# A graph network on eight cores: GpSimd makes the edge term of the heads' bias, and the mask comes two steps later

**Profiler page.** How to read it: one execution, slowest core, us unless ns; L and a number is a source line. 1 busy time by engine, 2 the same in 40 slices (tenths; PEclk the granted TensorE clock), 3 DMA queues, 4 the chain that set the end, 5 groups by cost and what they waited for, 6 DMA issues and landing times.

```text
span 469.2 us, 9742 instructions; the slowest of 8 cores (467.2 to 469.2 us)
## 1 busy us (share of the span) xinstructions
PE 437.1 (93%) x3792; PEld 386.1 (82%) x3792; DVE 358.6 (76%) x742; ACT 274.2 (58%) x472; POOL 164.2 (35%) x271
## 2 busy tenths in 40 slices
PE   7887999999999999999999999999989999899993
PEld 7675778788788778798989988899988999879983
DVE  5768999998998977966766786677856778567873
ACT  2328899889888887537173654533533546335461
POOL 2120531022022100130002766157770488604886
PEclk9999999999999999999999999999999999999998
DMA  7599400110129210522063404200000000000011
GB/s 210 139 221 190 118 29 19 47 46 3 46 67 249 58 37 7 174 90 89 2 167 92 121 16 76 60 1 1 0 1 0 2 2 1 0 1 2 23 34 35
DMA packets 18829, 29.08 MB, mean 62 GB/s; under 512 B 3544, under 2 KB 13152, under 8 KB 18784
## 3 DMA queue, kind: packets, MB, share of 16 engines
q1 hardware_dynamic: 18768, 28.46, 23.3%
q10 hardware_dynamic: 16, 0.00, 0.0%
HBM read 21.11 MB, written 1.05 MB: 47 GB/s over the span
## 4 chain that ended last, share of the span: by engine, by line
PE 62%; DVE 14%; ACT 10%; POOL 6%; issue 4%; DMA 3%; SPq 0%; POOLq 0%; DVEq 0%; ACTq 0%
PE heads_ps_t L1585 7%; PE heads_ps_o L1599 6%; PE heads_ps_s L1559 4%; PE att_ps_o L381 4%; PE att_ps_t L458 4%; PE att_ps_o L382 4%; PE att_ps_o L383 4%; DVE heads_score L1673 3%; PE att_ps_s L381 3%; PE att_ps_s L383 3%; PE att_ps_s L382 3%; ACT heads_prob L1496 2%; DMA q_stack<-mask 1%; DVE dir_y L909 1%; ACT heads_probT L1502 1%
## 5 line engine op out<-in xcount | busy, mean ns | idle before, releaser
L1673 DVE CUSTOM_DVE_ANT_0 heads_score<-heads_ps_s,bias_bias 128x1024 f32<-128x1024 f32 x64 | 77.8, 1216 | 10.4 <-PE heads_ps_s L1559 10.4
L1496 ACT ACTIVATE heads_prob<-heads_score,heads_row_min 128x1024 f32<-128x1024 f32 x64 | 73.5, 1148 | 20.2 <-DVE heads_row_min L1673 18.8
L1585 PEld LDWEIGHTS heads_ps_t<-ident,heads_prob 128*128 128x128 f32 x512 | 57.9, 140 | 23.0 <-ACT heads_prob L1496 10.7
L1585 PE MATMUL heads_ps_t<-ident,heads_prob 128*128 128x128 f32 x512 | 68.3, 276 | 7.5 <-DVE heads_attT_lo L1693 2.5
L381 PE MATMUL att_ps_o<-v_hi,att_prob_hi 128*128 128x258 f32 x192 | 56.3, 293 | 3.8 <-DVE att_y L568 2.1
L350 ACT ACTIVATE att_prob<-att_ps_t 128x512 f32<-128x512 f32 x48 | 26.1, 596 | 55.8 <-PE att_ps_t L458 55.8
L1005 POOL TENSOR_TENSOR bias_bias<-bias_bias,bias_edges 128x1024 f32<-128x1024 f32 x8 | 19.2, 2395 | 111.2 <-DVE bias_bias L991 111.2
L280 POOL TENSOR_TENSOR att_prob_lo<-att_prob,att_prob_hi 128x256 fp32r<-128x256 f32 x48 | 34.8, 747 | 57.3 <-ACT att_prob_hi L355 57.3
L382 PE MATMUL att_ps_o<-v_lo,att_prob_hi 128*128 128x258 f32 x192 | 54.2, 282 | 0.0
L383 PE MATMUL att_ps_o<-v_hi,att_prob_lo 128*128 128x258 f32 x192 | 54.1, 282 | 0.0
L1559 PE MATMUL heads_ps_s<-k_stack,q_stack 96*128 96x512 f32 x128 | 44.9, 433 | 3.2 <-DMA q_stack<-mask 1.6
(11 more groups left out here) (325 smaller groups left out, 1132.6 us busy)
## 6 DMA issues: line engine op xcount, KB each, us to landing
bias_bias<-adj SPq DMA_DIRECT2D x8, 512.0 KB, 3.9
mask<-adj SPq DMA_DIRECT2D x4, 1024.0 KB, 6.6
dir_adj_sb<-adj_turned SPq DMA_DIRECT2D x8, 512.0 KB, 4.0
k_stack<-mask SPq DMA_DIRECT2D x12, 256.0 KB, 5.9
q_stack<-mask SPq DMA_DIRECT2D x6, 384.0 KB, 7.2
mask<-L_gnn_w SPq DMA_DIRECT2D x2, 1024.0 KB, 9.4
x_a<-x SPq DMA_DIRECT2D x4, 256.0 KB, 4.5
out<-x_a SPq DMA_DIRECT2D x8, 128.0 KB, 1.7
```

The costliest lines, as they stand in the source:

```text
L1496: act.activation(prob[n % 2][:], score[n % 3][:], ACT.Exp, bias=row_min[n % 3][:], scale=-1.0, accum_out=sums[g % 3][:, h:h + 1]).then_inc ...
L1585: mm = pe.transpose(bank("turn", n, k)[:, c * P:(c + 1) * P], prob[n % 2][:, at:at + P], ident[:])
L1673: dve.tensor_tensor_reduce(score[n % 3][:], ps_s[n % 2][:], bias.bias[g % 2][:], 1.0, 3.0e38, ALU.add, ALU.min, row_min[n % 3][:]).then_in ...
```

**Starting point.**

- time, median of 3 runs: 471.29 us (471.13 to 471.68)
- profiled execution: its own time, span of its slowest core: 470.93 us, 469.2 us
- busy over the span: PE, DVE, ACT, POOL: 437.1, 358.6, 274.2, 164.2 us
- busy in the 30 us from 100 to 130 us: PE, DVE, ACT, POOL: 28.65, 28.00, 26.85, 2.40 us
- squares by ScalarE, over the heads stage: 16 of 622 ns (median)
- granted TensorE clock from 40 to 280 us: 1.00

**Computes.**

```python
nx = _ln(x, ln1_g, ln1_b)
q, k, v = heads(nx @ wq + bq), heads(nx @ wk + bk), heads(nx @ wv + bv)
adjf = adj.astype(float32)
bias = where(adj > 0, 0.1 * adj * adjf, -inf)       # edge_attr is adj too; one bias for all heads
scores = einsum('bhqd,bhkd->bhqk', q, k) / sqrt(32) + bias
out = einsum('bhqk,bhkd->bhqd', softmax(scores), v)
x1 = x + (out @ wo + bo)
```

**Patch.** The squares leave ScalarE. GpSimd makes the edges of a whole tile in two passes, a scaling of the integers by the square root of 0.1 and a product of the result with itself, in its own list just before it makes that tile's bias. VectorE's mask waits for this instead, and moves from step `h = 2` to step `h = 4` of the tile before.

```diff
+    def make_edges(self, pool, g):
+        adj, edges = self.bias[g % 2][:].bitcast(I32), self.edges[g % 2][:]
+        pool.wait_ge(self.adj_in[g % 2], 16 * (g // 2 + 1))
+        pool.tensor_scalar(edges, adj, EDGE ** 0.5, 1.0, ALU.mult, ALU.mult).then_inc(self.edge_part, 1)
+        pool.wait_ge(self.edge_part, g + 1)
+        pool.tensor_tensor(edges, edges, edges, ALU.mult).then_inc(self.edge_made, 1)

     def make_mask(self, dve, g):
-        dve.wait_ge(self.edge_made, 2 * g + 2)
+        dve.wait_ge(self.edge_made, g + 1)
...
-    def make_edges(self, act, g, part):
-        act.wait_ge(self.adj_in[g % 2], 16 * (g // 2 + 1))
-        if g >= 2:
-            act.wait_ge(self.bias_made, g - 1)
-        half = slice(part * self.N // 2, (part + 1) * self.N // 2)
-        act.activation(self.edges[g % 2][:, half], self.bias[g % 2][:, half].bitcast(I32), ACT.Square, scale=EDGE ** 0.5)\
-           .then_inc(self.edge_made, 1)
...
+            bias.make_edges(pool, 0)
             bias.make_bias(pool, 0)
...
-                if tile == ("Q", 1, 0):
-                    for part in range(2):
-                        bias.make_edges(act, 0, part)
...
+            bias.make_edges(pool, 1)
             bias.make_bias(pool, 1)
...
+            bias.make_edges(pool, 2)
             bias.make_bias(pool, 2)
...
             for g in range(3, T):
+                bias.make_edges(pool, g)
                 bias.make_bias(pool, g)
...
-                if h in (1, 2) and g < T - 1:
-                    bias.make_edges(act, g + 1, h - 1)
...
-                if h == 2 and g < T - 1:
+                if h == 4 and g < T - 1:
                     bias.make_mask(dve, g + 1)
```

More of the change, by code:

```diff
@@ L980, in __init__ @@
         self.adj_in = [nc.alloc_semaphore(name=f"{tag}_adj_in{j}") for j in range(2)]
-        self.mask_made, self.edge_made, self.bias_made = (
-            nc.alloc_semaphore(name=f"{tag}_{n}") for n in ("mask_made", "edge_made", "bias_made"))
+        self.mask_made, self.edge_part, self.edge_made, self.bias_made = (
+            nc.alloc_semaphore(name=f"{tag}_{n}") for n in ("mask_made", "edge_part", "edge_made", "bias_made"))
     def load(self, sp, g):
         sp.dma_start(self.bias[g % 2][:].bitcast(I32), self.adj_t[g]).then_inc(self.adj_in[g % 2], 16)
+    def make_edges(self, pool, g):
[4 more added lines that the diff above has]
+        pool.tensor_tensor(edges, edges, edges, ALU.mult).then_inc(self.edge_made, 1)
     def make_mask(self, dve, g):
-        dve.wait_ge(self.edge_made, 2 * g + 2)
+        dve.wait_ge(self.edge_made, g + 1)
         dve.tensor_scalar(self.bias[g % 2][:], self.bias[g % 2][:].bitcast(I32), 0.0, BIG, ALU.is_le, ALU.mult).then_inc(self.mask_made, 1)
-    def make_edges(self, act, g, part):
-        act.wait_ge(self.adj_in[g % 2], 16 * (g // 2 + 1))
-        if g >= 2:
-            act.wait_ge(self.bias_made, g - 1)
-        half = slice(part * self.N // 2, (part + 1) * self.N // 2)
-        act.activation(self.edges[g % 2][:, half], self.bias[g % 2][:, half].bitcast(I32), ACT.Square, scale=EDGE ** 0.5)\
-           .then_inc(self.edge_made, 1)
     def make_bias(self, pool, g):
```

**Outcome.** Slower: a run takes 1.1% more time than it did.

The changed kernel took 477.22 us in the median (476.50 to 478.92, 10 runs), beside 471.88 us (471.10 to 473.68, 10 runs) for the kernel before: a ratio of 1.011, 95% interval 1.0092 to 1.0127. It is slower by about 5.3 us. The direction was forecast; the size was not: 2.8 us were forecast, and the time lies above the stated range. In some executions, of the kernel before too, the cores of one die show a lower granted clock and the time is 3 to 10% longer; the times and ratios in this document leave these out.

What follows compares the result with a forecast made beforehand. The heads stage was taken as bound by VectorE and TensorE, with the chain of waits mostly through TensorE. Six tiles' 3.6 us less the first tile's 0.8 gave +2.8 us: 474.1 us, range 470.3 to 476.0, chance of slower 0.70.

Steps and rivals of the forecast that it cites:

- Without the squares, nothing is gained in the later tiles and about 0.8 us in the first: Heads stage: ScalarE's squares, 0.52 us each, are on the chain only in the first row tile; it returns about 0.8 us.
- At its new place the mask costs 0.5 to 0.7 us a tile: Heads stage: the 0.68 us mask directly ahead of a take starts it about 0.7 us later; 0.2 us is slack.
- The exponential ends late, and the transposes wait for it: After the delayed take: its exponential ends near 103.9 us, not 103.17, so transposes that began to load at 103.37 wait.
- The bias comes about when VectorE reaches the next tile's first take: End of a tile: GpSimd's 2.40 us bias after the mask comes about as VectorE reaches the next tile's first take.
- The sum, +2.8 us: Whole kernel: six tiles at 0.6 us make 3.6 us, the first tile gives back about 0.8 us; 474.1 us.
- GpSimd has room: GpSimd idled 14.74 us before one bias; two more passes, bounded by twice 2.40 us, fit into that gap.

**Why the prediction was wrong.**

**The main cause of the measured 5.3 us is the mask's new place.** Moved alone, with ScalarE still squaring, it made the kernel slower by a factor of 1.0076 (1.0043 to 1.0109) and the heads stage, from its first take to its last, longer by 3.1 us, from 135.1 to 138.2. In the changed kernel, without the squares, the stage was 2.7 us longer than before. The rest is a late start that the prediction did not have at all: GpSimd's passes for the first tile hold up VectorE ahead of the heads stage. In the profiled executions the slowest core's span grew by 5.9 us: the first take came 3.1 us later (37.9 us in place of 34.8), the stage took 2.7 us more, and the time behind the last take 0.1 us more.

- *Without the squares, nothing is gained in the later tiles and about 0.8 us in the first: right for the later tiles only.* With the edges on GpSimd, the mask at its old place and no hold-up, the stage took 134.2 us in place of 135.1, 0.9 us less, and the later tiles kept their 17.14 us; but the second tile gained as the first did, 0.4 to 0.5 us each. The chain of waits of the kernel before holds 0.28 us of a square at 59.31 us, in the second tile, which the prediction passed over. With the mask late, only 0.4 us of the gain is left (138.2 against 137.8 us).
- *At its new place the mask costs 0.5 to 0.7 us a tile: right in size for four of the seven tiles.* These went from 17.14 to 17.73 us. With the mask one step earlier, where VectorE waits for scores anyway, and the first passes begun later, all tiles were as short as with the mask at its old place and the kernel as fast as before: ratio 1.0008 (0.9986 to 1.0029).
- *The exponential ends late, and the transposes wait for it: the wrong link.* The link that held was VectorE's evacuation. It stands behind the take in VectorE's list, and it is what frees the PSUM bank for the second half of the transposes; TensorE waited 0.47 us for it, and showed no wait for the exponential of that take. Both links hang on the same take, so the size came out the same; that was luck.
- *The bias comes about when VectorE reaches the next tile's first take: right.* The wait was 0.26 us, in five of the tiles. It is not what costs: an extra VectorE operation of the mask's size at that place, with the bias ready 4 us early, gave tiles of 17.74 us as well.
- *The sum, +2.8 us: the heads stage grew by 2.7 us, but by luck in part.* The first tile was to become 0.8 us shorter and grew by 0.5; the second was to grow by 0.6 us and became 0.4 shorter; the seventh was to grow by 0.6 us and grew by 0.3. These errors cancel. The other four grew by 0.6 us each, as forecast.
- *"GpSimd has room": the step that failed.* The two passes were fitted into GpSimd's own gap in a steady tile, and the pair that is made for the first tile, ahead of the stage, was not looked at: what it costs VectorE was put at nothing. GpSimd had room there too; VectorE had not. On the slowest core VectorE's two normalising operations took 3.15 us in place of 0.73, everything behind them moved, and the first take came at 37.9 us, beside 35.1 on that core before.

What the late start is worth in the total is known only roughly. With GpSimd's passes for the first tile begun about 2 us later and the mask left late, the first take was back at 33.3 to 35.1 us on all cores and the ratio at 1.0079 (1.0041 to 1.0117), from 1.011 (1.0092 to 1.0127): 3.0 us over the kernel before in place of 5.3. With the mask at its old place, the same delay of the first passes made 1.0 us (472.58 in place of 473.56). In both pairs the intervals overlap.

With the mask at its old place and the first passes begun later, all edges on GpSimd, the kernel took as long as before: ratio 0.9993 (0.9968 to 1.0018). The two causes account for the loss.

The Trainium skill, page "SBUF — State Buffer", section "SBUF: two separate sides", says that VectorE and GpSimd share one pair of SBUF ports, that a VectorE operation in a two-port mode or with two SBUF inputs and a GpSimd operation take it by an exclusive lock and not by a split of bandwidth, and that the one who comes second is blocked for the whole of the other's instruction. The traces agree: the normalisation went on when GpSimd's passes of 1.05 and 1.89 us were over, and an extra 0.68 us operation of VectorE that met a 4.54 us addition of GpSimd took 4.10 us.

**What to carry to other kernels.**

Work that is moved to an idle engine has to be checked at each place where it runs, the first one ahead of the steady loop too, and against what the other engines do at that moment, not only against the idle time of the engine that gets it. For an engine that works through a list in order, ask what stands directly behind the place where an operation is put: here the mask put one step later was free, because a wait for scores stood behind it, and put two steps later it cost 0.6 us a tile, because no such wait stood there and the evacuation that frees a bank came late. When the metric is the slowest of eight cores, a collision that depends on when a DMA lands is paid as soon as one core meets it; in the profiled execution of the changed kernel three of the eight met it in full.

**What the runs showed of the hardware.**

**VectorE is held up by GpSimd only in some of its operations.** Held were those that read and write SBUF with one tensor input: the normalisation (3.15 us for two, from 0.73), the conversion of weights (1.50 us from 0.65, on core 4 of the changed kernel) and an extra operation of the mask's size that one run added (4.10 us from 0.68). Operations that read PSUM beside the same GpSimd passes kept their 0.75 us and 1.28 us for two, and the takes in the heads stage their 1.22 us. GpSimd is held up too when it comes second: on core 3 of the changed kernel VectorE's conversion of weights began at 15.63 us, and GpSimd's scaling, begun at 15.79, took 1.42 us in place of 1.05. The Trainium skill, page "VectorE: DVE Perf Modes", section "Mode 2×_2P — use both read ports for one tensor", says that an operation with a single SBUF tensor may use both of VectorE's read ports for it, and that one that reads PSUM can't; the split that the trace shows agrees.

**A low TensorE clock followed some of these hold-ups.** On core 7 of the changed kernel TensorE was busy for 2.51 of the 4 us from 14 to 18 us, and the granted clock then fell from 1.00 to 0.56 and 0.59, near the lower of its two levels (1.2 of 2.4 GHz); on the chain of waits one projection matmul took 0.43 us there, and 0.23 from 27 us on, at 1.00. On core 0, with the same 2.51 us busy, the clock stayed at 1.00, and in the kernel before, with no hold-up, core 7 ran at 0.74 from 10 to 14 us and 0.83 from 14 to 18 us. So that the hold-up lowers the clock is not shown. The columns are the stretch, its length, the busy times of PE, PEld, DVE, ACT and POOL, the granted clock, the DMA share and GB/s:

```profile
14.00:18.00 4.00, 2.51 (x16) 1.95 (x15) 3.60 (x4) 1.09 (x2) 3.15 (x4) 1.00 0.01 2
18.00:22.00 4.00, 3.45 (x15) 2.92 (x14) 2.64 (x6) 1.66 (x3) 0.00 (x0) 0.56 0.10 35
22.00:26.00 4.00, 3.74 (x10) 2.61 (x8) 1.80 (x3) 0.91 (x2) 0.00 (x0) 0.59 0.73 165
```

**GpSimd's product of a tile with itself is cheaper than its subtraction of two different tiles.** Over 128x1024 elements it took 1.89 us, the scaling of the integers 1.05 us, and the subtraction 2.37 us; a product of two different tiles was not run.
